# Expert down product in 512-column and 256-column matmuls, with a second VectorE addition

### Which function is being tuned?

```python
x = x + gnn(layernorm(x), edge_weight1, src, dst, ...)       # 3125 x 256
xf = layernorm(x)
top_w, top_i = top_k(xf @ Wg + bg, 2); top_w = softmax(top_w)
for e in range(8):
    h = gelu(xf @ W1[e] + b1[e], approximate=False)          # 256 -> 1024
    out = out + w_dense[:, e:e + 1] * (h @ W2[e] + b2[e])    # 1024 -> 256
x = x + out
```

### Which lines change?

The first matmul of each pair takes high rows against high and low weights side by side: 512 columns, which fill a whole bank, high weights in columns 0 to 255 and low weights in 256 to 511. The low rows meet the high weights in a second matmul of 256 columns into the first half. For each of the 8 chunks of the hidden rows that makes 2 matmuls instead of 3. VectorE now multiplies the first half by the scale and adds the bias as before, then waits for that result and adds the second half, times the scale. The semaphore `s_yb` counts two per tile, and ScalarE waits for the second.

```diff
--- before.py
+++ after.py
@@ -1566,7 +1566,7 @@
 
                 def weigh(it, u, e):
                     n = it * RING + u
-                    act.wait_ge(s_yb, n + 1)
+                    act.wait_ge(s_yb, 2 * n + 2)
                     act.wait_ge(s_add[u % 2], it * 32 + u // 2 * 16)
                     settle(act)
                     act.activation(yw[:, u % 2, :], yb[:, u % 2, :], ACT.Copy,
@@ -1632,6 +1632,9 @@
                     dve.scalar_tensor_tensor(out=yb[:, u % 2, :], in0=ps[:, YP + u % 2, 0:D], scalar=col(k2, e),
                                              in1=b2_s[:, bass.ds(e, 1), :].rearrange("p a d -> p (a d)"),
                                              op0=ALU.mult, op1=ALU.add).then_inc(s_yb, 1)
+                    dve.wait_ge(s_yb, 2 * n + 1)
+                    dve.scalar_tensor_tensor(out=yb[:, u % 2, :], in0=ps[:, YP + u % 2, D:2 * D], scalar=col(k2, e),
+                                             in1=yb[:, u % 2, :], op0=ALU.mult, op1=ALU.add).then_inc(s_yb, 1)
 
                 def tile_round(it, u, e, more_x, more_h):
                     n = it * RING + u
@@ -1693,11 +1696,15 @@
                         pe.wait_ge(s_ht[half][u % 2], 16 * (it * 2 + u // 2 + 1))
                         for c in range(HALF):
                             at = half * HALF + c
-                            for a, b in PASSES:
-                                w = w2_p[:, bass.ds(e, 1), b * WCH + at * D:b * WCH + (at + 1) * D]
-                                last = pe.matmul(ps[:, YP + u % 2, 0:D], hidT[u % 2][half][:, a * HALF + c, :],
-                                                 w.rearrange("p a d -> p (a d)"), start=(at + a + b == 0),
-                                                 stop=(at == KH - 1 and (a, b) == PASSES[-1]))
+                            w = w2_p[:, bass.ds(e, 1), :].rearrange("p a (b k) -> p (a b) k", b=2)
+                            for a in ((0, 1) if at == 0 else (1, 0)):
+                                if a == 0:
+                                    last = pe.matmul(ps[:, YP + u % 2, :].rearrange("p (b d) -> p b d", b=2),
+                                                     hidT[u % 2][half][:, c, :], w[:, :, at * D:(at + 1) * D],
+                                                     start=(at == 0), stop=(at == KH - 1))
+                                else:
+                                    last = pe.matmul(ps[:, YP + u % 2, 0:D], hidT[u % 2][half][:, HALF + c, :],
+                                                     w[:, 0, at * D:(at + 1) * D], start=False, stop=False)
                         last.then_inc(s_yp, 1)
 
                 def tile_round(it, u, e, more_x, more_h):
```

### What does the profiler show before the change?

How to read it: one execution, slowest core, us unless ns; L and a number is a source line. 1 busy time by engine, 2 the same in 40 slices (tenths; PEclk the granted TensorE clock), 3 DMA queues, 4 the chain that set the end, 5 groups by cost and what they waited for, 6 DMA issues and landing times. The chain is left out here.

```text
span 1031.7 us, 16756 instructions
## 1 busy us (share of the span) xinstructions
PE 699.0 (68%) x3651; PEld 446.9 (43%) x3652; DVE 694.3 (67%) x1694; ACT 491.4 (48%) x1061; POOL 629.1 (61%) x585
## 2 busy tenths in 40 slices
PE   3934544545545676676764676189999999999994
PEld 2622222223223343343332565146666666666663
DVE  4756877888788898676665456756666666666662
ACT  2523544544554555454444133445555555555552
POOL 6777777777777777777776441135544555445532
PEclk9965555555555555555555698589999999999998
DMA  7887788888988988776766499368877778878663
GB/s 247 266 297 247 266 275 286 296 293 270 325 291 252 331 307 286 224 251 218 238 221 213 116 396 306 96 138 129 131 122 124 128 130 134 127 124 132 115 101 44
DMA packets 203020, 219.03 MB, mean 212 GB/s; under 512 B 136259, under 2 KB 166426, under 8 KB 200662
## 3 DMA queue, kind: packets, MB, share of 16 engines
q1 hardware_dynamic: 168644, 144.42, 47.0%
q0 software_dynamic: 32272, 71.54, 28.4%
q10 hardware_dynamic: 2050, 2.49, 0.7%
HBM read 105.82 MB, written 85.09 MB: 185 GB/s over the span
## 5 line engine op out<-in xcount | busy, mean ns | idle before, releaser
L642 POOL DMA_INDIRECT arena<-h_rows,arena x379 | 385.8, 1018 | 117.2 <-issue 81.1
L1046 DVE SCALAR_TENSOR_TENSOR arena<-arena,ps 128x256 f32<-128x256 f32 x416 | 197.1, 474 | 120.8 <-ACT ps L780 114.2
L780 ACT ACTIVATE ps<-arena 128x256 f32<-128x256 f32 x416 | 187.5, 472 | 184.7 <-DMA arena<-h_rows,arena 144.3
L1488 POOL DMA_INDIRECT xs<-ffn_in,q_tok x56 | 81.9, 1462 | 159.6 <-DVE xs L1608 73.9
L1681 PE MATMUL ps<-arena,xs 128*128 x672 | 157.7, 385 | 29.5 <-DVE xs L1608 29.4
L1619 DVE SCALAR_TENSOR_TENSOR xs<-ps,k,arena 128x512 f32<-128x512 f32 x112 | 83.9, 751 | 76.8 <-PE ps L1681 76.7
L1496 POOL DMA_INDIRECT out_dram<-xs,q_tok x56 | 88.4, 1579 | 54.0 <-ACT xs L1572 50.1
L1625 DVE SCALAR_TENSOR_TENSOR xs<-xs,sh 128x512 f16<-128x512 f32 x112 | 84.2, 751 | 51.3 <-ACT xs L1564 45.1
L1681 PEld LDWEIGHTS ps<-arena,xs 128*128 128x128 f16 x672 | 66.1, 99 | 109.3 <-issue 48.6
L1556 ACT ACTIVATE xs<-xs 128x512 f32<-128x512 f32 x112 | 69.6, 621 | 60.3 <-DVE xs L1619 60.3
L1564 ACT ACTIVATE xs<-xs,sh 128x512 f16<-128x512 f32 x112 | 80.2, 716 | 21.2 <-ACT xs L1556 21.0
(11 more groups left out here) (263 smaller groups left out, 1163.6 us busy)
## 6 DMA issues: line engine op xcount, KB each, us to landing
running_max<-arena SPq DMA_DIRECT2D x104, 512.0 KB
arena<-in_L_ffn_W_dram SPq DMA_DIRECT2D x16, 1024.0 KB, 6.5
w_parts<-arena SPq DMA_DIRECT2D x8, 1024.0 KB, 11.1
arena<-h_rows,arena POOLq DMA_INDIRECT x379, 4.2
arena<-w_parts SPq DMA_DIRECT2D x5, 1024.0 KB, 8.8
arena<-in_L_ffn_b_dram SPq DMA_DIRECT2D x8, 512.0 KB, 7.4
early_columns<-arena SPq DMA_DIRECT2D x4, 896.0 KB, 5.1
h_rows<-arena SPq DMA_DIRECT2D x25, 128.0 KB, 4.0
```

The costliest lines, as they stand in the source:

```text
L642: pool.indirect_dma_start(gath[:, s, :], None, h_dram, bass.IndirectOffsetOnAxis(index, 0), bounds_check=last_h, oob_is_err=False)\
L780: act.activation(scaled(g, s), gath[:, s, :], ACT.Copy, scale=col(w_e, g * G + s)).then_inc(s_scaled, 1)
L1046: dve.scalar_tensor_tensor(out=run[:, k, s, :], in0=before, scalar=col(flag, g * G + s), in1=scaled(g, s), op0=ALU.add, op1=ALU.max).then_ ...
L1488: pool.indirect_dma_start(tg[:, n % RING, :], None, x2_dram, bass.IndirectOffsetOnAxis(q_tok[:, n:n + 1], 0), bounds_check=last_tok, oob_i ...
```

### How fast was the old version?

| | before |
|---|---|
| time, median of 3 runs | 1032.56 us |
| profiled execution | 1033.42 us, span 1031.7 us |
| mean granted TensorE clock | 0.718 of full speed |
| TensorE matmul (PE) busy | 699.0 us, 68% |
| VectorE (DVE) busy | 694.3 us, 67% |
| ScalarE (ACT) busy | 491.4 us, 48% |
| GpSimd (POOL) busy | 629.1 us, 61% |
| PE busy, 820 to 880 us | 54.92 us of 60, granted clock 1.00 |
| DVE and ACT busy, 820 to 880 us | 38.26 and 32.08 us |

### Faster or slower?

Change in run time: +0.45%.

The changed kernel took 1036.29 us (median of 20 runs, 1033.41 to 1039.12) against 1031.59 us for the kernel before (20 runs). The ratio is 1.0045, with a 95% interval from 1.0032 to 1.0057. The change makes the kernel slower by about 4.7 us of 1032. A ratio is estimated from all the runs on both sides, so it need not equal the quotient of the two medians.

A forecast was written before the change was run, and what follows sets the result against it. The prediction took the expert stage's loop through up product, VectorE bias, ScalarE's Gelu and scaling, and token operands as the bound. It summed 1032.6 + 0.7 plus a little for failing margins to 1034 us, 8 times in 10 between 1030 and 1042.

The forecast's parts named there:

- TensorE gains nothing from fewer matmuls: Down product on TensorE, expert stage: equal columns, 2.78 us per tile becomes 2.81 us; the saved weight loads already overlapped.
- The down product lies beside the chain: Expert stage: up product's first half, VectorE bias, Gelu and scaling, token operands close the loop; the down product is outside it.
- the gap of 0.98 us: VectorE, tile shown: idle from 843.56 to 844.54; the added operation, about 0.68 us, was to fit with 0.3 left.
- hand-over: VectorE between its two down-product operations: waiting for the first and working out an address, put at about 0.2 us.
- A little for tiles in which the margin fails: Expert stage: unsized extra in the sum for tiles where VectorE's added operation does not fit its idle time.
- 0.7 us for the last tile: End of the expert stage: only there does the added VectorE operation show, its 0.7 us added to 1032.6.
- The rival that was named: ScalarE: slower hand-over makes weighting overrun Gelu's start 0.1 to 0.2 us per tile, about 1041 us; over 0.5% slower: 0.25.

### Why the time came out near the forecast, and where the extra microseconds are

The changed kernel took 1036.3 us where 1034 was predicted, in a range from 1030 to 1042, with 0.68 on a change within 0.5%. The measured ratio, 1.0045 (1.0032 to 1.0057), is just inside that bound, and its interval reaches beyond it. The forecast started from 1032.6 us and added 1.4; the kernel before has a median of 1031.6 us over 20 runs, and the change added 4.7. So the time fell into the range although the increase was more than three times the forecast one, and a base that was 1 us too high made the miss look smaller: to that extent it was luck.

**The main cause.** VectorE's new wait for the completion of its own first operation on the down product holds back its sequencer, and with it a register load that stands behind it once in four tiles, right ahead of the bias operation on the next up product, for which ScalarE waits. The load starts at 825.5 and not at 824.4 us in the turn compared, and takes 0.605 us (median of 13) where it took 0.313. Each such round, from one start to the next of an operation that ScalarE does once per tile, grew from 6.05 to 6.32 us; the last 51 rounds grew by 3.3 us together. The wait alone, put into the old kernel without a second operation, gave the same long rounds (51 rounds in 314.7 us, where the old kernel needed 311.2 and the changed one 314.5), though its time of 1034.3 us against 1032.3 (ratio 1.0016, 0.9997 to 1.0034) isn't clear of noise. With the second operation but no wait there were none (310.8 us; ratio 0.9983, 0.9969 to 0.9997). The full change with only the load moved behind the bias operations took them away (311.4 us; total 1033.4 us against 1032.8 for the old kernel, ratio 0.9997, 0.998 to 1.0013).

**TensorE gains nothing from fewer matmuls: right.** 24 matmuls of 256 columns became 8 of 512 and 8 of 256, so the columns stay equal, and the prediction set 2.81 us per tile against 2.78; in the round read it was 2.76 against 2.78. TensorE was busy for 54.2 us of 60 where it was 54.9. With the new matmuls and no second operation the kernel took 1031.9 us against 1032.8, ratio 1.0001 (0.9981 to 1.0022).

**The down product lies beside the chain, which the up product's bias closes: right.** The rounds without the register load kept their lengths (6.22, 6.05 and 6.12 us against 6.27, 6.05 and 6.10), and in the round read from the timeline the bias still came 1.81 us behind the start of the up product.

**The second operation fits into the gap of 0.98 us: right in three rounds of four, with a hand-over that was sized too high.** It was put at 0.2 us and measured 0.03 us, so that 0.46 us of the gap were left in the round compared, and not 0.3. In the fourth round the register load filled the gap and more. The Trainium skill, page "VectorE: DVE Perf Modes", section "The DRAIN you can't avoid", reports that a semaphore after each of eight copies took no more time than one after the last. The traces here differ from that: the two operations start 0.51 us apart with the wait and 0.40 us apart without it (there the second also reads and writes other buffers), and the wait alone made one round in four longer by 0.27 us.

**"A little for tiles in which the margin fails": the step that was mis-sized.** In the prediction's sum this term stood beside 0.7 us for the last tile, and the total of 1034 us leaves it 0.7 us. The last tile cost 0.5 us (26.0 us from the last round's start to the end, where it was 25.5), and the rounds in which the margin failed cost 3.3 us. The margin was read from one round in the middle of a turn, and the round that carries the register load was not looked at. There the load stands between the wait and the next bias operation in VectorE's program order.

**The rival that was named, ScalarE's weighting overrunning Gelu in every tile, did not happen.** The weighting ended 0.38 us ahead of Gelu in the round read. The time was lost on VectorE's sequencer and once in four tiles.

**What stays open.** Why the load takes 0.6 us behind the wait and 0.31 us elsewhere isn't settled. It is long in all three kernels in which it stands right behind the wait (medians of 0.605, 0.602 and 0.610 us), and short in the four others (0.313, 0.313, 0.312 and 0.332 us). With a load of 0.31 us the bias would have come about 0.29 us earlier, at 1.80 us behind the up product's start, where 1.81 us is the normal distance; so the length of the load is worth the whole delay, given its late start. That is worked out from the rows, not tried. Also the rounds and the end make 3.8 us, and the medians differ by 4.7; the 0.9 us between them are within the interval (3.3 to 5.9 us) and not accounted for.

### What carries over to other kernels?

VectorE's wait for its own result held back what stood behind it in program order, also a register load and address work that are not counted as busy: the load started 1.1 us later. Before adding such a wait, look at all rounds of an unrolled or looped turn, the one with the register load above all, and put such a load where the engine waits for another one anyway; here that took the 51 rounds from 314.5 back to 311.4 us. A gap read from a single round holds for that round only.

### What did the runs show of the hardware?

The register load from on-chip memory took 0.31 us or 0.6 us on VectorE depending on its place. The Trainium skill, page "DMA: Bandwidth & Descriptors", section "Latency and other measured facts", gives about 600 ns as the floor of a tensor load. The trace goes below that: VectorE's 13 loads in the kernel before took 0.307 to 0.322 us, and of VectorE's only those behind the wait took 0.59 us and more. ScalarE's own load of the same register changed too, from a median of 0.369 to 0.724 us, and was 0.378 us with the wait alone. It cost nothing that the rounds show: with only VectorE's load moved it still took 0.731 us, and no round was long.

TensorE's granted clock at the start of the expert stage differs between the profiled executions. The kernel before, in the stretch from 690 us:

```profile
690.00:700.00 10.00, 10.00 (x59) 6.11 (x58) 5.42 (x9) 4.74 (x9) 5.19 (x4) 0.87 0.73 132
```

The clock was 0.87 of full speed (2.4 GHz) there on average: TensorE had been idle for 2.80 us before 689.05 us, and behind that the granted clock was at half speed (1.2 GHz) from about 689.2 to 692.7 us, so that the 12 matmuls of an up product took 4.45 us and not 2.76. One round at this place took 7.15 us. In the changed kernel TensorE was idle for 2.53 us at the same place, the clock stayed at full speed, and the round took 5.93 us. The round took 7.09 to 7.20 us in all three kernels with the old matmuls, and with the new ones 7.02 us in one and 5.93 us in three, so whether the matmuls have a part in it isn't settled. These 1.2 us are the main reason why the profiled spans differ by only 2.7 us (1031.7 and 1034.4): 3.8 us from the rounds and the end, less 1.2 here.
